# Merging stages of a two-layer transformer stack: weight unpacking inside the first projection, output projection inside the quantised layer, projection to logits as one stage

**Trace summary.** The page is one execution under the profiler, slowest core; times in us unless marked ns, Lnnn a source line. Parts: engine busy times, 40 slices in busy tenths (PEclk is TensorE's granted clock), DMA queues, the critical chain, the costliest instruction groups (busy, mean ns, idle before and its releaser), DMA issues. The chain is left out here.

```text
span 3497.3 us, 54544 instructions
## 1 busy us (share of the span) xinstructions
PE 2845.7 (81%) x16808; PEld 1315.9 (38%) x16808; DVE 2074.3 (59%) x4159; ACT 1417.7 (41%) x2046; POOL 883.8 (25%) x1083
## 2 busy tenths in 40 slices
PE   6688888550999999579979999998643699999888
PEld 3233333110444444234423333332223345666333
DVE  5688888388333333143336666664556577776786
ACT  3266666422223222133325555555324313765232
POOL 0012112144122223133321111111543101222762
PEclk9799999775999999789979999999875799999999
DMA  4311111460000000312233222222646403987542
GB/s 141 92 40 46 41 47 44 99 151 0 1 24 12 12 12 24 127 58 108 100 95 75 64 69 70 71 68 54 171 143 227 161 37 135 315 308 278 194 155 97
DMA packets 236809, 346.74 MB, mean 99 GB/s; under 512 B 97575, under 2 KB 132007, under 8 KB 228112
## 3 DMA queue, kind: packets, MB, share of 16 engines
q1 hardware_dynamic: 220320, 307.60, 28.6%
q0 software_dynamic: 15360, 30.26, 2.9%
q10 hardware_dynamic: 1008, 7.34, 0.5%
HBM read 242.78 MB, written 122.16 MB: 104 GB/s over the span
## 5 line engine op out<-in xcount | busy, mean ns | idle before, releaser
L792 DVE TENSOR_REDUCE b_mx<-b_pS 128x1 f32<-128x512 f32 (+3 forms) x1536 | 787.9, 553 | 271.3 <-PE b_pS L675 205.5
L757 ACT ACTIVATE b_pt<-b_pA 128x1024 bf16<-128x1024 f32 (+7 forms) x768 | 580.3, 808 | 523.7 <-PE b_pA L697 517.5
L675 PE MATMUL b_pS<-b_ks,b_qs 96*128 96x512 bf16 (+7 forms) x1536 | 488.7, 341 | 107.2 <-DVE b_mx L792 64.1
L654 POOL TENSOR_SCALAR_AFFINE_SELECT b_pt<-b_pt 128x256 bf16<-128x256 bf16 (+1 forms) x512 | 202.2, 407 | 961.7 <-ACT b_pt L757 961.6
L711 PE MATMUL b_pO<-b_pt,b_vt 128*33 128x512 f32 (+7 forms) x2304 | 383.3, 440 | 0.2
L697 PE MATMUL b_pA<-b_qs,b_ks 97*128 97x512 f16 (+7 forms) x1536 | 371.9, 328 | 3.6 <-ACT b_pt L757 3.5
L1948 PE MATMUL m_pG<-m_xT,we 128*128 128x512 f16 x1536 | 345.4, 382 | 6.8 <-DMA m_xT<-xnt 6.8
L1408 PE MATMUL d_pG<-d_xT,d_Wg 128*128 128x512 bf16 x1408 | 316.8, 388 | 15.0 <-DVE d_hf L1287 14.1
L675 PEld LDWEIGHTS b_pS<-b_ks,b_qs 96*128 96x128 bf16 (+1 forms) x1536 | 148.4, 97 | 454.2 <-DVE b_mx L792 338.9
L444 PE MATMUL a_pQ<-a_xT,a_W 128*128 128x512 f16 (+1 forms) x1024 | 228.8, 384 | 2.4 <-DVE a_xT L305 1.7
L679 PE MATMUL b_pS<-identb,mask_qk 128*128 128x128 bf16 x1024 | 230.1, 225 | 0.0
(11 more groups left out here) (262 smaller groups left out, 3778.9 us busy)
## 6 DMA issues: line engine op xcount, KB each, us to landing
qk<-a_qk SPq DMA_DIRECT2D x24, 1024.0 KB
b_qs<-qk SPq DMA_DIRECT2D x128, 128.0 KB, 2.7
b_ks<-qk SPq DMA_DIRECT2D x128, 128.0 KB, 2.8
ot<-b_ot SPq DMA_DIRECT2D x128, 128.0 KB
c_at<-ot SPq DMA_DIRECT2D x64, 256.0 KB, 4.9
c_rb<-rs SPq DMA_DIRECT2D x64, 256.0 KB, 7.1
m_ws<-in_L_ffn_Wg SPq DMA_DIRECT2D x64, 256.0 KB
m_ws<-in_L_ffn_Wu SPq DMA_DIRECT2D x64, 256.0 KB
```

Source lines behind the costliest of these rows:

```text
L654: nc.gpsimd.affine_select(out=diag, in_=diag, compare_op=ALU.is_ge, fill=0.0, base=0, pattern=[[0, 2], [1, P]], channel_multiplier=-1).the ...
L675: last = nc.tensor.matmul(pS[:, slot, 0:w], qs[u][0:KR, a, i * P:(i + 1) * P], ks[u][0:KR, a, half * CH:half * CH + w], start=True, stop=n ...
L757: nc.scalar.activation(pt[:, n % RINGP, :, 0:w], pA[:, n % 2, :, 0:w], ACT.Exp, scale=scale).then_inc(s_exp, 1)
L792: nc.vector.tensor_reduce(mx[:, half, a, i:i + 1], pS[:, (u * USES + idx) % 2, 0:w], AX.X, ALU.max).then_inc(s_mx, 1)
```

**Old kernel.**

| | us |
|---|---|
| median of three executions (3491.59 to 3500.09) | 3495.14 |
| profiled execution, its own time | 3499.03 |
| profiled execution, span | 3497.3 |
| TensorE busy | 2845.7 (81%) |
| VectorE busy | 2074.3 (59%) |
| ScalarE busy | 1417.7 (41%) |
| GpSimd busy | 883.8 (25%) |

**Reference program.**

```python
x = x + _layernorm(_L0_attn_ref(_layernorm(x), W_qkv, b_qkv, W_out, b_out))   # bf16, causal, 16 heads of 32
x = x + _layernorm(_L0_ffn_ref(_layernorm(x), gate_up_packed, gate_up_scales, down_packed, down_scales))
x = x + _layernorm(_L1_attn_ref(_layernorm(x), Wqkv, bqkv, Wo, bo))           # fp32
x = x + _layernorm(_L1_ffn_ref(_layernorm(x), Wr, router_bias, Wg, Wu, Wd, Sg, Su, Sd))
# L0_ffn: 4-bit weights, 8 to an int32, one f16 scale per 128 inputs
#   w = LUT[nibble] * scale;  h = silu(x @ gate.T) * (x @ up.T);  y = h @ down.T;  y / rms(y)
# L1_ffn: softmax(x @ Wr + bias), top 4 of 64 experts with 128 places each, plus 2 shared experts
```

**Patch.**

`project_unpack` replaces `project` for the first layer: the packed words and scales are loaded while it runs, and each of its 8 chunks unpacks one of 8 parts of the weights (a quarter of the gate/up columns, or a quarter of the down columns). VectorE cuts and combines bits, GpSimd scales and subtracts, ScalarE rounds. Copies of transposed tokens go from VectorE to ScalarE. `merge_ffn` replaces the first `merge_heads` and `quantised_ffn`: the output projection of chunk c+1 is interleaved with the gate and up products of chunk c. `merge_route` replaces the second `merge_heads` and `route`: in step i chunk i is projected, chunk i-1 normalised and chunk i-2 transposed and multiplied by the router's weights; the tokens are read from device memory instead of kept on the chip. The loops of the three new functions are unrolled.

```diff
+def project_unpack(nc, tag, X, x_rows, first_in, identb, eps_col, w_qkv, b_qkv, QK, V, words, scales, raw, Wg, Wd):
...
+            def _(dve):
...
+                def unpacked(part):
+                    q = part // 2
+                    after(dve, s_wf, part - 1)
...
+                        if part % 2 == 0:
+                            w = wgu[:, gw * q:gw * (q + 1)]
+                            field(bits_gu[:, r, :], w, r, 0)
+                            last = field(sign[:, r, :], w, r, 1)
...
+                    if part % 2 == 0:
+                        last = nc.vector.tensor_tensor(bits_gu[:, :, :], bits_gu[:, :, :], sign[:, :, :], ALU.bitwise_or)
...
+                for c in range(NCH):
+                    if c == 0:
+                        dve.wait_ge(s_x, 16 * (len(X_CUTS) - 1))
+                    if c + 1 < NCH:
+                        normalise(c + 1)
+                    if c == 0:
+                        dve.wait_ge(s_raw, RAW_IN)
+                        unpacked(0)
+                    after(dve, s_out[c % 2], 32 * (c // 2))
+                    for t in range(TPC):
+                        v_out(c, t)
+                    if c + 1 < NCH:
+                        unpacked(c + 1)
...
+            def _(pool):
+                def scaled(part):
+                    pool.wait_ge(s_bits, part + 1)
+                    pool.wait_ge(s_sc, part + 1)
+                    if part % 2 == 0:
+                        last = nc.gpsimd.tensor_tensor(wf_gu[:, :, :], bits_gu[:, :, :].bitcast(F16),
+                                                       factor[:, :].unsqueeze(1).to_broadcast([P, KD, 2 * gw]), ALU.mult)
...
+            def _(act):
...
+                act.wait_ge(s_raw, RAW_IN)
+                factors(0)
+                for c in range(NCH):
...
+                        if m == 4:
+                            high(c)
+                            if c + 1 < NCH:
+                                factors(c + 1)
+                    if c + 1 < NCH:
+                        turned(c + 1)
...
+def merge_ffn(nc, tag, XB, identb, eps_col, OT, SM, RS, w_out, b_out, Wg, Wd, X2):
...
+            def _(pe):
...
+                for c in range(NCH):
+                    more = c + 1 < NCH
+                    for j in range(NI):
+                        up(c, j)
+                        if more and 0 <= j - FIRST_ROWS < TPC:
+                            merged(c + 1, j - FIRST_ROWS)
+                    for t in range(TPC):
+                        down(c, t)
+                        if more and t == 2:
+                            for b in range(B2):
+                                turn(c + 1, b)
...
+            def _(dve):
...
+                for c in range(NCH):
+                    more = c + 1 < NCH
                     for j in range(NI):
+                        product(c, j)
+                        if more and j < KD:
+                            scaled(c + 1, j)
+                        if more and 0 <= j - FIRST_ROWS - 1 < TPC:
+                            last = projected(c + 1, j - FIRST_ROWS - 1)
+                        if more and j == FIRST_ROWS + TPC:
+                            variancea(last)
+                        if more and j == SHIFT_AT:
+                            scalea(c + 1)
+                    for t in range(TPC):
+                        if more and t == 1:
+                            variance(c + 1)
+                        if more and t == 2:
+                            normalised(c + 1)
+                        last = output(c, t)
                     if more:
+                        turned(c + 1)
+                    rms(c, last)
...
+def merge_route(nc, tag, ident16, eps_col, OT, SM, RS, w_out, b_out, w_r, b_r, X2, shared, WE, lg, X3, XN, XT):
...
+            def _(dve):
...
+                for i in range(NCH + 2):
+                    for t in range(TPC):
+                        if valid(i + 1):
+                            scaled(i + 1, t)
+                        if valid(i):
+                            last = projected(i, t)
+                    if valid(i):
+                        variance(last, st, tmp, vb, s_var)
+                    if valid(i - 1):
+                        dve.wait_ge(s_X, i * TPC)
+                        for k in range(TPC):
+                            last = steps.did(nc.vector.bn_stats(st2[:, k, :], xr[:, (i - 1) % 2, k, :]))
+                    if valid(i):
+                        scale(i, s_z, s_sd, sd, rs, tmp, off, s_rs)
+                    if valid(i - 1):
+                        variance(last, st2, tmp2, vb2, s_var2)
...
+                    if valid(i - 1):
+                        scale(i - 1, s_xf, s_sd2, sd2, rs2, tmp2, off2, s_rs2)
...
-        project(nc, "a0_", False, XB, loaded, identb, eps_col, l0_wqkv, l0_bqkv, QK0, V0)
+            project_unpack(nc, "a0_", XB, x_rows, first_in, identb, eps_col, l0_wqkv, l0_bqkv, QK0, V0, packed[0:3],
+                           packed[3:6], quads, Wg, Wd)
...
-        weights_in = start_loads(nc, "packed_in", quads)
-        merge_heads(nc, "c0_", False, XB, eps_col, OT0, SM0, RS0, l0_wo, l0_bo)
...
-        quantised_ffn(nc, "d0_", XB, identb, ident16, eps_col, packed, weights_in, X2)
+        merge_ffn(nc, "d0_", XB, identb, eps_col, OT0, SM0, RS0, l0_wo, l0_bo, Wg, Wd, X2)
...
-            merge_heads(nc, "c1_", True, X, eps_col, OT1, SM1, RS1, l1_wo, l1_bo, X3)
...
-        route(nc, "e_", X3, ident16, eps_col, wr, br, shared, WE, lg, XN, XT)
+        merge_route(nc, "c1_", ident16, eps_col, OT1, SM1, RS1, l1_wo, l1_bo, wr, br, X2, shared, WE, lg, X3, XN, XT)
```

More of the change, by code:

```diff
@@ L895, in merge_heads, with after, heads, xin @@
         s_sd = a.sem("sd")
[L896 to L906, removed]
+        s_xn = a.sem("xn")
+        s_pT = a.sem("pT")
+        s_xT = a.sem("xT")
+        s_q = a.sem("q")
+        s_qdone = a.sem("qdone")
+        s_v = a.sem("v")
+        s_vdone = a.sem("vdone")
+        s_shift = a.sem("shift")
+        s_bits = a.sem("bits")
+        s_wf = a.sem("wf")
+        s_wh = a.sem("wh")
+        s_wl = a.sem("wl")
+        s_out = [a.sem(f"out{u}") for u in range(2)]
+        def after(engine, sem, value):
+            if value > 0:
+                engine.wait_ge(sem, value)
+        def heads(ap):
+            return ap.rearrange("p (h w) -> p h w", h=HEADS)
+        def xin(c, k):
+            return X[:, c * TPC + k, :]
+        factor_main = factor[:, 0:NB * 2 * dw].rearrange("p (b o) -> p b o", b=NB)
+        factor_rest = factor[:, NB * 2 * dw:(NB + NR) * 2 * dw].rearrange("p (t o) -> p t o", t=NR)
+        def pieces(part, W_):
+            q = part // 2
+            if part % 2 == 0:
+                return [(wf_gu[:, :, :], Wg[W_][:, :, 2 * gw * q:2 * gw * (q + 1)])]
+            cols = slice(2 * dw * q, 2 * dw * (q + 1))
+            return ([(wf_main[:, b, :, :], Wd[W_][:, KD * b:KD * (b + 1), cols]) for b in range(NB)]
+                    + [(wf_rest[:, :, :], Wd[W_][:, NB * KD:NI, cols])])
         with nc.Block() as block:
@@ L938, in _ @@
[L938 to L968, removed]
@@ new lines, in _ @@
+                sp.dma_start(W[:, :, :], w_qkv.rearrange("(k p) n -> p k n", p=P)).then_inc(s_w, 16)
+                sp.dma_start(bv_in[:, :], b_qkv[2 * D:3 * D].partition_broadcast(P)).then_inc(s_const, 16)
+                with nc.allow_non_contiguous_dma(reason="the bias as a column per 128 outputs, once"):
+                    sp.dma_start(bq_in[:, :], b_qkv[0:2 * D].rearrange("(m p) -> p m", p=P)).then_inc(s_const, 16)
+                for lo, hi in zip(X_CUTS, X_CUTS[1:]):
+                    sp.dma_start(X[:, lo:hi, :], x_rows[:, lo:hi, :]).then_inc(s_x, 16)
@@ new lines, in _, with low @@
+            @block.gpsimd
+            def _(pool):
+                def scaled(part):
+                    pool.wait_ge(s_bits, part + 1)
+                    pool.wait_ge(s_sc, part + 1)
+                    if part % 2 == 0:
+                        last = nc.gpsimd.tensor_tensor(wf_gu[:, :, :], bits_gu[:, :, :].bitcast(F16),
+                                                       factor[:, :].unsqueeze(1).to_broadcast([P, KD, 2 * gw]), ALU.mult)
+                    else:
+                        for b in range(NB):
+                            nc.gpsimd.tensor_tensor(wf_main[:, b, :, :], bits_main[:, b, :, :].bitcast(F16),
+                                                    factor_main[:, b, :].unsqueeze(1).to_broadcast([P, KD, 2 * dw]), ALU.mult)
+                        last = nc.gpsimd.tensor_tensor(wf_rest[:, :, :], bits_rest[:, :, :].bitcast(F16),
+                                                       factor_rest, ALU.mult)
+                    last.then_inc(s_wf, 1)
+                def low(part):
+                    pool.wait_ge(s_wh, part + 1)
+                    for (wf, wl), (_, wh) in zip(pieces(part, 1), pieces(part, 0)):
+                        last = nc.gpsimd.tensor_tensor(wl, wf, wh, ALU.subtract)
```

(233 more changed lines are left out.)

1075 lines of the change are left out of this document (519 added, 556 removed).

**Effect.** The kernel now needs 3.3% less time.

The changed kernel took 3379.37 us, median of four executions (3375.83 to 3385.98), beside 3496.01 for the kernel before (now the median of four): a ratio of 0.9669, with a 95% interval of 0.965 to 0.9688. The span of the profiled execution fell from 3497.3 to 3377.9 us, by 119.4.

A forecast was written before the change was run, and what follows sets the result against it. It took TensorE to bind the quantised loop, VectorE the first projection, and transfers, VectorE and round trips the joined routing. Its terms summed to 3495 - 129 + 25 - 74 = 3317 us, range 3270 to 3385.

The forecast's parts named there:

- The total: Whole kernel: 3495 - 129 + 25 - 74 = 3317 us, range 3270 to 3385; chance of faster 0.96.
- the largest term: Merge and unpacking leave the path between attention and the gate products: 217 - 46 - 27 - 15 = 129 us saved.
- The stretch behind attention: End of attention to first gate product: only one chunk's merge stays, so 217 us become 46.
- The quantised loop: Quantised layer's loop, bound by TensorE: lengthens by 27 us for the merge's matmuls and 15 for late transposed tokens.
- the second term: Quantised loop: transposed tokens arrive after the last down product is read, 2 us a chunk, 15 in all.
- The first term: Quantised loop: the merge's 128 matmuls, at 0.213 us each, add 27 us.
- The first projection: First projection: VectorE becomes the limit and the first chunk waits for all packed loads, 25 us lost.
- The joined routing: Second merge plus routing: 314 us in sequence become one pipeline of ten steps, 240 us; 74 saved.
- The estimate of throughput: Joined routing: 24 us a step, 240 in all, bounded by transfers, VectorE and round trips between engines.
- The opposite outcome: VectorE's queue stalls TensorE, 12 us a chunk in projection and quantised loop, routing stays 314: 3543 us; slower, chance 0.02.

**Why the prediction was right, and where its terms were not.**

**The main cause.** The kernel became 117 us faster because the merge of the heads and the unpacking left the path between the first attention and the first gate product. With attention in between, that stretch fell from 737.2 to 564.0 us, by 173.2; 30 us came back as a longer quantised loop and 58 as a longer projection, and the joined routing gave 36. With the projection and the unpacking apart again, and the rest as changed, the kernel took 3409.15 us, 29.8 more: the unpacking's move is worth 30 us of the gain, and its price in the projection, 57.6 us, eats the greater part of the 87 us (57.6 + 29.8) that a stage of its own takes. No run put the merge back alone; by subtraction, as an estimate, its move is worth 173.2 - 87.4 - 29.7 = 56 us.

**The total** was forecast as 3317 us, in 3270 to 3385. The direction and the largest term were right. That 3379.37 lay 6 us inside the range is in part luck: the projection came out 33 us dearer than forecast and the joined routing gave 38 less, against 12 us that the quantised loop cost less, and the slowest of the four executions, 3385.98, lay outside.

**The stretch behind attention** was to fall from 217 to 46 us, since only one chunk's merge stays ahead of the first gate product. It fell by 173.2, with attention in between, against a forecast of 171. This step was right as a whole; its parts were not measured one by one.

**The quantised loop** was to grow by 42 us: 27 for 128 more matmuls at the loop's own rate of 0.213 us, and 15 because the transposed tokens reach the loop only after the last down product is read. It grew by 29.7. From the first gate product to the last store TensorE's busy time grew by 16.4 us (549.8 to 566.2), and its idle time by 13.3. So the second term was about right, though not as a plain addition: the wait for the tokens is there, up to 2.9 us a chunk and 21.3 in all, but a wait of 14.1 us that the old loop had for the product of gate and up has all but gone. The first term was too large. The first chunk's 16 products run ahead of the loop and were counted twice, which is 3.4 us; the other 7 fit TensorE's clock, granted at 1.00 over the loop where it was 0.98 before (2% of 562 us is 11), but no run tested that.

**The first projection** was to lose 25 us, to VectorE's added cuts and ORs and to the first chunk's wait for the packed words. It lost 57.6. This step failed, and not by that wait, which cost nothing on balance: TensorE stood 17.1 us for the packed words, but the stage now begins with one chunk of tokens, and VectorE's first V addition (of the bias to a V product) began at 43.14 us, against 42.75 before. The loss is in the chunks, 20.3 us from one's V additions to the next one's instead of 11.7. VectorE's work alone does not make that, at 13.8 us a chunk instead of 9.1. Two things came on top that a sum of VectorE's work doesn't hold. First the order: VectorE cuts a chunk's bits before it normalises the next chunk, so the square root on ScalarE comes late (7.98 us of idling in one chunk) and the evacuations queued behind it stop TensorE (6.18 us there). With the unpacking put behind the normalisation, these waits of TensorE fell from 32.3 to 5.0 us (without the first chunk's), but the kernel only from 3379.37 to 3370.15.

Then the lock: some of VectorE's instructions, even tiny ones, stand still until GpSimd is done with a large tile. A sum over four columns lasted 3.23 us and ended with GpSimd's scaling of 5.55; in the kernel with the later unpacking a 0.20 us cut lasted 5.54 us beside a subtraction of 5.51. With three quarters of that subtraction left out as well, the cut took 1.55 us, the first score product came at 180.7 instead of 202.8 us, and the kernel took 3353.27, so order and lock, with the work left out, account for about 22 of the 57.6. Of the other 35 us, 9 lie ahead of the first V addition (52.18 against 42.75), which now has two parts of the weights unpacked before it, and 26 in the chunks, where VectorE is busy 13.5 of 15.6 us: that fits VectorE's work as the limit, as forecast, but no run tested it. The forecast had the same meeting of the two engines before it, in the old unpacking, where a scaling took 8.28 us beside a subtraction (3.09 without one). It moved the scaling to a GpSimd that it called nearly idle, and put what a busy GpSimd does to VectorE at nothing; GpSimd's busy time there went from 7 to 69 us.

The Trainium skill has this rule, in "SBUF — State Buffer", section "Who interferes with whom": VectorE and GpSimd share a pair of ports, and an instruction of VectorE with two inputs in SBUF, or in a mode that uses both ports, is held for the whole of a GpSimd instruction that reads SBUF and started first. The traces here agree: the sum (two inputs) and the cut end within 0.1 us of GpSimd's end, while the statistics (one input), 2.46 us for four, took no longer beside the same scaling than in the kernel before with GpSimd idle. The cut has one input, so by this rule it must have run in a mode with both ports; the traces do not name modes.

**The joined routing** was to save 74 us with steps of 24 us, bounded by transfers, VectorE and round trips. It saved 36.3, with steps of 30. This step failed too, and it was the larger miss. The estimate of throughput was sound, and the order in TensorE's queue was missed: the products of chunk i alternate with the transposes of chunk i-2, and the first transpose waits for GpSimd's low halves (what rounding the tokens to f16 leaves), made at the end of the step before, so three products stand 12.84 us behind it. With the four products put ahead of the four transposes, a step took 23.4 us, the stage 239.5 us (240 were forecast) and the kernel 3329.76.

**The opposite outcome**, a slower kernel of 3543 us, rested on TensorE stalling 12 us in every step of the projection and of the quantised loop because VectorE holds two chunks' work, with nothing gained in the routing. A stall did come in the projection, at 8 to 9 us a chunk (20.3 against 11.7 between V additions), but not in the quantised loop, where VectorE was busy for 272 of 595 us. The joined routing stalled in every step, behind GpSimd, and still took 36 us less than its two stages.

**What to carry to other kernels.**

When stages are joined, count the work of each engine, and then walk one step of each in-order queue: an instruction that waits for the end of the step before holds everything queued behind it, and moving it behind the ready work cost nothing and gave 50 us here. Put the filler work of a limiting engine where that engine waits anyway, not ahead of what other engines wait for. Work that is moved to GpSimd is not free for VectorE: here GpSimd instructions of 5.5 us stretched VectorE's of 0.2 us to as much, so look for rows of VectorE that end together with one of GpSimd.

**What was not expected of the hardware.**

In the quantised loop TensorE paused once a chunk in both kernels. The rows give from:to, length, busy us of TensorE, its weight loads, VectorE, ScalarE and GpSimd, then the granted clock, DMA share and GB/s. In the kernel before, a pause of 2.02 us ended at 960.79, and the 5 us from 960 show a granted clock of 0.66:

```profile
955.00:960.00 5.00, 3.78 (x18) 1.51 (x16) 4.30 (x9) 2.84 (x5) 2.71 (x3) 1.00 0.00 0
960.00:965.00 5.00, 4.21 (x12) 1.62 (x13) 1.94 (x4) 0.63 (x1) 3.38 (x3) 0.66 0.37 152
```

In the kernel after, a longer pause of 2.93 us (up to 843.60) left it at full speed:

```profile
840.00:845.00 5.00, 2.07 (x11) 0.90 (x10) 3.73 (x14) 0.30 (x1) 0.00 (x0) 1.00 0.00 0
845.00:850.00 5.00, 5.00 (x25) 2.25 (x23) 4.50 (x10) 2.18 (x3) 3.07 (x3) 1.00 0.01 3
```

A clock of 0.66 over 5 us is time spent partly at the lower of the two levels (1.2 GHz instead of 2.4). The pauses differ in place (two gate products into a chunk, and between the down and the gate products); why one was followed by the lower clock and the other not stays open.
